# Squares of both planes of queries and keys summed by TensorE in one accumulation

**Profiler page.** One profiled execution on the slowest core, in us unless ns is written; L12 is line 12 of the kernel. 1 busy time (PEld: TensorE's weight loads), 2 busy tenths in 40 slices (PEclk: granted clock), 3 DMA queues, 4 the chain that ended last, 5 costly groups with the idle time before them and its releaser, 6 DMA issues.

```text
span 660.9 us, 9612 instructions
## 1 busy us (share of the span) xinstructions
PE 572.9 (87%) x2779; PEld 461.6 (70%) x2779; DVE 334.2 (51%) x1023; ACT 293.9 (44%) x626; POOL 300.6 (45%) x356
## 2 busy tenths in 40 slices
PE   1979899999999799969686889889969999999965
PEld 1869688888886678645545566667857887778853
DVE  4364632111152866776787859583763113342563
ACT  4553443555556445553333234334515555555400
POOL 4147777400175234024545777610157505752770
PEclk9999999999999998987586879969979999999996
DMA  9999636755595332102111222221345756987643
GB/s 286 378 338 326 198 109 213 233 161 155 154 255 169 104 96 65 49 24 63 34 48 48 80 88 80 87 76 27 99 135 185 241 162 202 282 260 235 203 139 117
DMA packets 85073, 102.56 MB, mean 155 GB/s; under 512 B 8160, under 2 KB 76576, under 8 KB 85024
## 3 DMA queue, kind: packets, MB, share of 16 engines
q1 hardware_dynamic: 50528, 47.00, 24.0%
q0 software_dynamic: 12288, 33.57, 16.1%
q10 hardware_dynamic: 22208, 21.37, 9.4%
HBM read 47.38 MB, written 54.53 MB: 154 GB/s over the span
## 4 chain that ended last, share of the span: by engine, by line
PE 61%; DVE 18%; DMA 5%; issue 5%; POOL 4%; ACT 4%; SPq 1%; POOLq 0%; ACTq 0%; DVEq 0%
PE g_ps L515 22%; PE side L515 20%; PE y_ps L515 10%; PE t_ps L518 4%; POOL g_sb L1044 3%; PE side L518 3%; DMA hb<-slots_in 2%; ACT xn L752 2%; PE a_ps L518 2%; DVE qk_sb L960 1%; DVE stats L848 1%; DVE x_all L833 1%; DVE x_all L924 1%; DMA sw_d<-L_ffn_sw_down 1%; DMA g_sb<-slots_out,slot 1%
## 5 line engine op out<-in xcount | busy, mean ns | idle before, releaser
L1044 POOL DMA_INDIRECT g_sb<-slots_out,slot x128 | 128.7, 1006 | 131.5 <-issue 130.6
L515 PE MATMUL g_ps<-w_all,hT 128*128 x652 | 158.8, 387 | 3.8 <-ACT hT L713 3.6
L1029 POOL DMA_INDIRECT slots_in<-xn,slot x128 | 128.5, 1004 | 61.9 <-issue 37.5
L822 DVE TENSOR_TENSOR prod<-prod,g_ps 128x256 f32<-128x256 f32 x116 | 47.9, 413 | 211.0 <-ACT prod L725 211.0
L515 PEld LDWEIGHTS g_ps<-w_all,hT 128*128 128x128 f32 x652 | 119.8, 193 | 23.4 <-issue 10.0
L725 ACT ACTIVATE prod<-g_ps 128x256 f32<-128x256 f32 x116 | 43.9, 379 | 118.4 <-PE g_ps L515 118.4
L515 PE MATMUL y_ps<-w_all,aT 128*128 x326 | 86.3, 387 | 0.0
L713 ACT ACTIVATE hT<-t_ps 128x512 f32<-128x512 f32 x84 | 48.6, 584 | 52.2 <-ACT y_sb L740 27.2
L515 PE MATMUL side<-hA,qk_w 128*128 128x512 f32 x128 | 62.2, 631 | 2.5 <-ACT hA L777 1.8
L740 ACT ACTIVATE y_sb<-y_ps 128x512 f32<-128x512 f32 x84 | 49.1, 585 | 33.5 <-PE y_ps L515 32.8
L752 ACT ACTIVATE xn<-x_all,scl 128x256 f32<-128x256 f32 x96 | 49.8, 589 | 29.7 <-POOL scl L1018 29.3
(11 more groups left out here) (101 smaller groups left out, 766.8 us busy)
## 6 DMA issues: line engine op xcount, KB each, us to landing
hb<-slots_in SPq DMA_DIRECT2D x79, 256.0 KB, 3.1
slots_out<-y_sb ACTq DMA_DIRECT2D x79, 256.0 KB, 3.6
slots_in<-nrm SPq DMA_DIRECT2D x2, 4992.0 KB, 20.0
x_all<-L_attn_x SPq DMA_DIRECT2D x8, 512.0 KB, 6.6
out<-x_all SPq DMA_DIRECT2D x8, 512.0 KB, 3.5
slots_in<-xn,slot POOLq DMA_INDIRECT x128, 2.7
g_sb<-slots_out,slot POOLq DMA_INDIRECT x128, 3.4
slots_in<-nrm SPq DMA_DIRECT2D x1, 1920.0 KB, 28.0
```

Source lines behind the costliest of these rows:

```text
L515: return nc.tensor.matmul(dst, a, b, start=start, stop=stop, skip_group_check=True)
L822: V.tensor_tensor(prod[:, q % PROD_RING, 0:n], prod[:, q % PROD_RING, 0:n], up, ALU.mult).then_inc(mul_done, 1)
L1029: G.indirect_dma_start(out=slots_in[part], out_offset=bass.IndirectOffsetOnAxis(ap=slot[:, s, c, t:t + 1], axis=0), in_=xn[:, tile_of(s, t ...
L1044: G.indirect_dma_start(out=g_sb[:, r, c], out_offset=None, in_=slots_out[part], in_offset=bass.IndirectOffsetOnAxis(ap=slot[:, s, c, t:t + ...
```

**Old kernel.**

| what | value |
|---|---|
| time, median of 3 runs | 670.69 us |
| lowest and highest of them | 665.42 and 672.04 us |
| the profiled execution's own time | 662.72 us |
| its span | 660.9 us |
| PE busy | 572.9 us, 87% |
| PEld busy | 461.6 us, 70% |
| DVE busy | 334.2 us, 51% |
| ACT busy | 293.9 us, 44% |
| POOL busy | 300.6 us, 45% |
| TensorE's mean granted clock | 0.928 of full speed |

**Computes.**

```python
q = (x @ W_q.T).reshape(B, S, H, hd)
kv = (x @ W_kv.T).reshape(B, S, H, hd)
qf = jnp.fft.fft(q, axis=-1)
kvf = jnp.fft.fft(kv, axis=-1)
qf = _l2_normalize_complex(qf)      # z / sqrt(sum(|z|^2)) of each head
kvf = _l2_normalize_complex(kvf)
kvf = jnp.cumsum(kvf, axis=1)
qv = qf * kvf
values_hat = jnp.fft.ifft(qv, axis=-1).real.astype(x.dtype)
return values_hat.reshape(B, S, D) @ W_o.T
```

**Patch.** The operations `qadd` and `kadd` leave the plan. TensorE now waits until ScalarE has read all four planes out of PSUM and then multiplies each plane of squares by the same 0/1 matrix, four matmuls into one accumulation where there were two. The squares stay in `sq` until TensorE has read them, and so ScalarE waits for the inverse roots of the group before ahead of the next group's squares.

```diff
-STAGES = (("stat", "A", 0), ("scale", "A", 2), ("apply", "A", 3), ("turn", None, 5), ("q", None, 7), ("qadd", None, 9),
-          ("k", None, 10), ("kadd", None, 12), ("sq", None, 13), ("inv", None, 17), ("spread", None, 19),
+STAGES = (("stat", "A", 0), ("scale", "A", 2), ("apply", "A", 3), ("turn", None, 5), ("q", None, 7), 
+          ("k", None, 10), ("sq", None, 13), ("inv", None, 17), ("spread", None, 19),
...
                 elif name == "sq":
-                    i = n_attn[("wo",) + op[1:]]
-                    pe.wait_ge(sq_summed, 2 * i + 2)
+                    for name in "qk":
+                        for plane in range(2):
+                            pe.wait_ge(*read((name,) + op[1:], plane))
                     dst = bank_free(op, 0)
                     for t in range(GT):
                         c = slice(t * P, (t + 1) * P)
                         for j in range(2):
-                            ins = MM(dst[:, 2 * HEADS * t:2 * HEADS * (t + 1)], sq[:, j, 0, c],
-                                     cst[:, C_SELN + 32 * j:C_SELN + 32 * (j + 1)], j == 0, j == 1)
+                            for plane in range(2):
+                                ins = MM(dst[:, 2 * HEADS * t:2 * HEADS * (t + 1)], sq[:, j, plane, c],
+                                         cst[:, C_SELN + 32 * j:C_SELN + 32 * (j + 1)], j + plane == 0, j + plane == 2)
                     ins.then_inc(side_full, 1)
...
                     if i >= 2 and name == "q":
                         act_e.wait_ge(o_done, 2 * (i - 1))
+                    if i >= 1 and name == "q":
+                        act_e.wait_ge(inv_done, i)
...
-                elif name in ("qadd", "kadd"):
-                    i = n_attn[("wo",) + op[1:]]
-                    j = "qk".index(name[0])
-                    for plane in range(2):
-                        dve.wait_ge(*read((name[0],) + op[1:], plane))
-                    V.tensor_tensor(sq[:, j, 0], sq[:, j, 0], sq[:, j, 1], ALU.add).then_inc(sq_summed, 1)
```

More of the change, by code:

```diff
@@ L378, in build @@
         side_full, side_read = sem("side_full"), [sem(f"side_read{b}") for b in range(2)]
-        sq_summed, inv_done = sem("sq_summed"), sem("inv_done")
+        inv_done = sem("inv_done")
         cum_done = sem("cum_done")
```

**Predicted.** The attention stage was taken as bound mostly by TensorE's own stream. 20 us of added matmuls less 6 us of removed additions gave at most 14 us, about halved to +7 us: 678 us, range 667 to 686 us.

**After the run.** The edit cost 0.99% of the run time.

The changed kernel takes 672.13 us (median of 20 runs, 667.7 to 678.79). The kernel before, on the same chip, takes 668.74 us (median of 20 runs, 660.71 to 673.12). The ratio is 1.0099 with a 95% interval of 1.0073 to 1.0124. On 668.74 us that is 6.6 us slower (4.9 to 8.3). This ratio and all that follow compare only the faster executions of each kernel (those over 1.5% above the kernel's fastest are left out, among them one of 1146.9 us of the kernel before), so they are not the quotients of the medians. The two medians here lie 3.4 us apart, so the size of the loss is less sure than the interval alone suggests. The two profiled executions lie 12.4 us apart (spans 673.3 and 660.9 us), so not all of that difference belongs to the change, and sizes are taken from the ratio.

What follows compares the result with a forecast made beforehand.

Steps and rivals of the forecast that it cites:

- added matmuls: Head sums, attention stage: sixteen more records in each of eight groups, five at full clock and three lower, cost TensorE 20 us.
- removed additions: Attention stage: at most the eight key additions lie on the chain, 8 x 0.7 = 5.6 us come off.
- the halving: About half of 14 us taken off, for TensorE's idle time elsewhere and VectorE freed of two in-order waits, leaving +7 us.
- The stage is bound mostly by TensorE's own stream: Attention stage, 200 to 480 us: TensorE has little idle time and the chain of waits runs through its matmuls.
- latency path: Added head-sum matmuls stand between squares and Newton steps, so all 20 us are on the path where that latency is the chain.
- upper mark: TensorE's 10.3 us of waits for the additions, of which the 5.6 us coming off were called a part.
- The other side: VectorE delivers earlier, TensorE idles less and keeps the full clock: 663 us; chance 0.17 for faster by over 1%.

**Why the prediction was right, and which of its steps were not.**

The prediction gave +7 us, as 20 us of added matmuls less 6 us of removed additions, halved. The time rose by 6.6 us (4.9 to 8.3; the medians alone lie 3.4 us apart). The changed kernel's 672.13 us lies in the predicted range of 667 to 686 us, 6 us below its middle, 678. The ratio of 1.0099 lies just within 1%, while the greater chance, 0.45, was on slower by over 1%. That the change in time came out so near is luck: the two terms were both off, and the halving made up for them.

**The main cause.** The kernel is slower because the second set of sixteen head-sum records in each of the eight groups occupies TensorE for more time than the removed additions had kept it waiting. In the two traces the head sums grew from 18.7 to 32.0 us (+13.3), and the idle time ahead of them fell from 10.3 to 3.1 us (-7.2). Together that is +6.1 us. Without the additions, but with only one plane summed and so no added matmul, the kernel was 8.3 us faster; from there to the changed kernel, with the second plane's matmuls, it is 15 us.

The same account, stretches of the head sums and idle time ahead of them against the kernel before, each from one profiled execution, follows the measured times in the other kernels (us):

| kernel | head sums | idle ahead | sum against before | measured |
|---|---|---|---|---|
| before | 18.7 | 10.3 | | |
| changed | 32.0 | 3.1 | +6.1 | +6.6 |
| additions gone, one plane | 15.2 | 3.3 | -10.5 | -8.3 |
| additions kept, matmuls doubled | 37.1 | 10.3 | +18.4 | +20.6 |
| changed, additions beside and unused | 32.1 | 3.1 | +6.2 | +4.6 |
| additions kept, matmuls four times, all ahead of the signal | 89.4 | 10.3 | +70.7 | +73.3 |
| the same work, three quarters of it behind the signal | 95.2 | 10.3 | +76.5 | +68.4 |

**The stage is bound mostly by TensorE's own stream.** This held. With the sixteen records of a group made 64, the kernel took 68.4 us more where the 48 added ones stood behind the signal that releases VectorE, and 73.3 us more where all stood ahead of it. VectorE waited 18.7 us for its sums in the one and 89.2 us in the other. The prediction also argued that the added records stand between the squares and the Newton steps and so lie on a latency path. That part costs little: with 70 us less of VectorE's waits 5 us came back, or about 11 us when it is counted that the head sums themselves happened to take 5.8 us longer there.

**The removed additions were put at no more than 5.6 us.** This term was too small. In the changed kernel's trace 7.2 us of idle time went. Without the additions and with no matmul added, 8.3 us came off; its interval, 5.3 to 11.3, reaches down to the 5.6 us, but in that trace 7.0 us of idle time went and the head sums took 3.5 us less, none of them at the low clock. With the doubled matmuls in place, making TensorE wait for additions whose result nobody used raised the time from +4.6 to +18.0 us, so the wait was worth about 13 us there. The step that failed is "eight additions of 0.7 us": TensorE's wait is set by when VectorE gets to the addition, which in one group came 2.9 us after the squares were ready, behind a product and three updates of `x_all`. The trace of before had the better number, 10.3 us of waits in seven places, and the prediction used it only as an upper mark. Of these, 3.1 us stayed, as waits for ScalarE's copies.

**The added matmuls were put at 20 us, five groups at the full clock and three at the low one.** The size was too large for this kernel. Before the change two groups and not three were at the low clock (3.23 and 3.62 us, the other six 1.97), 18.7 us in all. From the kernel with one plane to the changed one the head sums grew by 16.8 us and the time by 15 us. Seven of the eight stretches took 3.65 to 3.90 us, 32 records at about the full clock, and only one took 6.06 us. The 20 us came out almost exactly where the additions were kept, +20.6 us. There TensorE stood idle for 0.9 to 2.2 us ahead of the records in seven of the groups, and in six of them the clock was below full in the run: 4.68 us in the first group against 3.66 us in the changed kernel. The two terms were added as if they were independent, while removing the wait made the added matmuls cheaper. In the changed kernel with additions beside it that nobody uses, one added wait for them took the mean granted clock from 0.921 to 0.906 (averages over 12 and 6 executions).

**Half was taken off for idle time that later work could fill, and for VectorE's freed order.** Neither was found. The account of the head sums arrives in the time nearly whole where this little work was added, and TensorE's idle time in the whole span fell by 7.8 us, of which 7.2 us are the waits ahead of the head sums, so that next to nothing was filled elsewhere. Sixteen additions put back beside the path, with their waits and 11 us of VectorE's time, left the kernel at +4.6 us; its interval, 2.3 to 6.9, overlaps that of the changed kernel, 4.9 to 8.3. The halving happened to stand in for a removed wait that was put too small and added matmuls that were put too dear.

**The other side, 663 us by an earlier VectorE and a full clock,** did not come. Its mechanism is there, but small. On one chip the kernel before had a mean granted clock of 0.916 over 17 executions and the changed kernel with unused additions beside it 0.921 over 12, and yet that kernel was the slower one by 4.6 us. That the clock in the two profiled executions went the other way, from 0.928 to 0.913, says nothing here, since it varies from 0.906 to 0.931 among the executions of the changed kernel alone.

In the first group's stretch of the changed kernel the 32 records follow each other every 3.66 / 32 = 0.114 us at a granted clock of 1.00, and weight loads are busy for all of the 3.66 us. The Trainium skill, "TensorE: Matmul & The Clock Gate", section "LDWEIGHTS (loading the stationary operand)", gives a load's time by the number of columns of the weights, P / 1.2 ns, which is 107 ns for 128 columns. The spacing at the full clock is 7% above that. The two are not the same thing, though: a load's own record lasts 192 ns (median) in the trace, and in the sixth group of the kernel before, at a granted clock of 0.50, the sixteen records were 3.62 / 16 = 0.226 us apart. The 107 ns thus fit the spacing at the full clock alone.

**What to carry to other kernels.**

Where one engine waits for a short step of an engine that works in order, the price of that step is the waiting engine's idle time in the trace, less the wait that takes its place (10.3 less 3.1 us here), and not the step's own duration (5.6 us). An operation that moves to the engine that is already the bound paid nearly its whole duration here, so compare the added stretch with the removed idle time directly, group by group. On TensorE look at the granted clock behind the wait as well: here 32 such records took 3.66 us without a wait and 4.68 us behind one.

**What the runs showed of the hardware.**

Some long runs of matmuls with 128-column weights and 32 moving columns lost the clock in midcourse. Behind an idle time of 0.92 us, a run of 32 records began at a granted clock of 1.00 (2.4 GHz) and continued at 0.57, that is for the most part at the lower level of 1.2 GHz. A run of 64 records, behind the same idle time, had 0.72 over its 9.93 us. TensorE was busy with these records throughout, and the same group's run without idle time ahead held 1.00.

That a wait of this kind lowers the clock is best seen over many executions. Two kernels differ in one wait alone, that of TensorE for additions whose result nobody uses. Their mean granted clock is 0.921 without it (12 executions, 0.915 to 0.927) and 0.906 with it (6 executions, 0.897 to 0.916), while TensorE has the same matmuls to do. It is not a fixed rule for one run: behind 0.98 us of idle time the third group's 32 doubled records took 3.76 us at 1.00, and in the changed kernel one stretch (6.06 us, behind 1.36 us of idle time) ran at 0.59 while another behind 1.37 us took 3.90 us at 0.94. What decides between them was not tried.
